# Chunk-by-chunk attention with absorbed weights read back from scratch memory, six waves beside it, and batched reads in the expert stage

### What is the reference?

```python
x = x + attn(layernorm(x))                  # 32 heads, latent of 64, rotary part of 64, causal within 128 tokens
x = x + wkv(time_decay, time_first, layernorm(x), ctx)   # a recurrence along the 128 tokens, per feature
x = x + ffn(layernorm(x))                   # 8 experts of 176, top 2 of them, plus a shared one of 704 with a sigmoid gate

# attn: q = rms(h @ q_a) @ q_b; kv = rms(c_kv) @ kv_b; out = softmax(q k^T * scale) v @ o_w
# ffn:  C = top-2 routing weights; sum_e C[t, e] * swiglu_e(x) + sigmoid(x @ Wsg) * swiglu_shared(x)
```

### What does the change do?

- Attention goes by chunk first and by head group within it (128 steps in 4 chunks of 32, no hardware loop). In chunk 0 each group's `mw` (1 MB with both parts) and `wo` (0.5 MB) are made and saved to scratch memory in HBM (`mws`, `wos`); in chunks 1 to 3 they are read back, 24 reads of each, issued by GpSimd.
- As a chunk is complete after its 32 steps, two waves run beside each of chunks 1 to 3 (six in all, each now with its parts 17, 18 and 19: transposes, row places and the scatter of rows). Two waves are left for the shared expert, whose 24 tiles now stand in 24 slots.
- The gates of the shared expert are spread for a chunk at once. The 0-filling of the scratch rows (65 DMAs) is issued before attention instead of beside it.
- The expert numbers are loaded 8 at a time. The rows for the combine have a buffer for every chunk and are all read at once.
- Buffers move accordingly (`wo` and `mw` with two group slots, four `hh`, 2 instead of 4 early pieces).

```diff
-NB = NH // HB
-BQ = NCH * BC * HB // HG
-HALVES = NCH * HB // HG
+BQ = NG * BC
+NQ = NCH * BQ
...
-WAVE_STARTS = (11, 21)
...
+WAVE_STARTS = (3, 17)
...
-MW_SLOTS = (19, 21, 25, 27)
-WO_SLOTS = (1, 5)
...
-EARLY = 4
+EARLY = 2
 NW = TOK // WT
+LATE_WAVES = NW - WAVES
 RW = D + 2
...
+AT_ONCE = 8
...
-HALF_SLOTS = 2 * 34
-TILE_SLOTS = (0, 2, 4, 6, 8, 10) + tuple(range(12, 18)) + tuple(range(20, 26)) + tuple(range(28, 34))
...
+HALF_SLOTS = 2 * TILES
...
-PE_TAILS = {0: ((0, 17), (0, 18)), 1: ((1, 16), (1, 17)), 3: ((1, 18),)}
-DVE_TAILS = {1: ((0, 18),), 4: ((1, 18),)}
-ACT_TAILS = {0: ((0, 17),), 2: ((1, 16),), 4: ((1, 17),)}
-POOL_TAILS = {2: ((0, 19),), 6: ((1, 19),)}
...
+def wave_parts(slots, c, k):
+
+    return [(WAVES * (c - 1) + i, part) for i in range(WAVES if c else 0) for part in slots.get(k - WAVE_STARTS[i], ())]
...
+        mws_d = nc.dram_tensor("mws", (NG, 2, 128, HG * 256), F32, kind="Internal").ap()
+        wos_d = nc.dram_tensor("wos", (NG, 2, 128, NP * D), F32, kind="Internal").ap()
...
+            def save_mw(grp):
+                sp.wait_ge(mwl_set, 2 * grp + 2)
+                sp.wait_ge(rot_set, 2 * grp + 2)
+                sp.dma_start(mws_d[grp:grp + 1, :, :, :].rearrange("g i p n -> p (g i) n"), f32(mw[:, grp % 2, :, :, :, :].rearrange("p l h a n -> p l (h a n)"))
+                             ).then_inc(mw_saved[grp % 2], 16)
+
+            def save_wo(grp):
+                sp.wait_ge(wol_set, grp + 1)
+                sp.dma_start(wos_d[grp:grp + 1, :, :, :].rearrange("g i p n -> p (g i) n"), f32(wo[:, grp % 2, :, :, :].rearrange("p l a n -> p l (a n)"))
+                             ).then_inc(wo_saved[grp % 2], 16)
...
+            sp.wait_ge(fill_set, 1)
+            for j in range(FILLS):
+                fill_scratch(j)
...
+            for n in range(NQ):
+                c, k = n // BQ, n % BQ
+                if n + LEAD < NQ:
+                    swap_halves(n + LEAD, n % 2)
+                if c == 0:
+                    if k % BC == 2 and k // BC + 2 < NG:
+                        grp = k // BC + 2
+                        sp.wait_ge(mw_done, 2 * grp + 2)
+                        if grp + 1 < NG:
+                            sp.wait_ge(rot_set, 2 * grp + 2)
+                            load_m(grp + 1)
+                        save_mw(grp)
+                    if k % BC == 3:
+                        sp.wait_ge(wo_done, k // BC + 1)
+                        if k // BC + 1 < NG:
+                            load_v(k // BC + 1)
+                    if k % BC == 0 and k:
+                        save_wo(k // BC - 1)
+                elif k == 0 and c == 1:
+                    save_wo(NG - 1)
+                if c == 1 and k == 0:
                     load_v_wave(0)
-                    for n in range(STAGES):
-                        load_piece(n)
...
+                for i in range(WAVES):
+                    w = WAVES * (c - 1) + i + 1
+                    if c and k == WAVE_STARTS[i] + 9 and w < NW:
+                        sp.wait_ge(wkv_done, w)
+                        load_v_wave(w)
+                if c == NCH - 1 and k in (0, 1, 6, 10):
+                    load_piece((0, 1, 6, 10).index(k))
+            for h in range(HALF_SLOTS):
+                for n in pieces_at(h):
+                    if n + STAGES < PIECES:
+                        load_piece(n + STAGES)
+                if h == 8:
+                    sp.wait_ge(wkv_done, NW - 1)
+                    load_v_wave(NW - 1)
 
...
-            for c in range(NCH + 1):
-                if c < NCH:
-                    now(sp, comb_done, c - 1)
-                    for k in range(TOPK):
-                        sp.dma_start(ysr[:, c % 2, k, :, :], ys_d[TOK * k + CH * c:TOK * k + CH * c + CH, :]
-                                     .rearrange("(b p) n -> p b n", p=128)).then_inc(ys_in[c % 2], 16)
-                if c:
-                    sp.wait_ge(comb_added, KT * c)
-                    sp.dma_start(out_d[:, :, toks(c - 1)], x[:, :, toks(c - 1)]).then_inc(out_done, 16)
+            for c in range(NCH):
+                for k in range(TOPK):
+                    sp.dma_start(ysr[:, c, k, :, :], ys_d[TOK * k + CH * c:TOK * k + CH * c + CH, :]
+                                 .rearrange("(b p) n -> p b n", p=128)).then_inc(ys_in[c], 16)
+            for c in range(NCH):
+                sp.wait_ge(comb_added, KT * (c + 1))
+                sp.dma_start(out_d[:, :, toks(c)], x[:, :, toks(c)]).then_inc(out_done, 16)
...
+            def load_mw(c, grp):
+
+                if c == 1:
+                    pool.wait_ge(mw_saved[grp % 2], 16 * (NG // 2))
+                pool.wait_ge(qp_done, BQ * c + HG * grp - HG)
+                pool.dma_start(mw[:, grp % 2, :, :, :, :].rearrange("p l h a n -> p l (h a n)"), mws_d[grp:grp + 1, :, :, :].rearrange("g i p n -> p (g i) n").bitcast(F32R)
+                             ).then_inc(mw_in[grp % 2], 16)
+
+            def load_wo(c, grp):
+
+                if c == 1:
+                    pool.wait_ge(wo_saved[grp % 2], 16 * (NG // 2))
+                pool.wait_ge(y_done, KT * (NG * c + grp - 1))
+                pool.dma_start(wo[:, grp % 2, :, :, :].rearrange("p l a n -> p l (a n)"), wos_d[grp:grp + 1, :, :, :].rearrange("g i p n -> p (g i) n").bitcast(F32R)
+                             ).then_inc(wo_in[grp % 2], 16)
+
+            for n in range(NQ):
+                c, k = n // BQ, n % BQ
...
+                ahead = n + 11
+                if ahead % BC == 0 and BQ <= ahead < NQ:
+                    load_mw(ahead // BQ, ahead % BQ // BC)
+                if c and k % BC == 0:
+                    load_wo(c, k // BC)
+                if c == 0 and k % BC == 1 and k // BC + 2 < NG:
+                    for i in range(2 * (k // BC + 2), 2 * (k // BC + 3)):
+                        rot_parts(i, i)
+                if c == NCH - 1 and k in (6, 10):
+                    low_piece((k - 6) // 4)
+                for w, part in wave_parts(POOL_SLOTS, c, k):
+                    pool_part(w, part)
 
...
+                    pe.wait_ge(mw_in[head // HG % 2], 16 * (NG // 2 * (c - 1) + head // HG // 2 + 1))
...
+            for n in range(NQ):
+                c, k = n // BQ, n % BQ
+                if n + LEAD < NQ:
+                    queries(n + LEAD)
+                if n + 1 < NQ:
+                    scores(n + 1)
+                for w, part in wave_parts(PE_SLOTS, c, k):
+                    pe_part(w, part)
+                if n:
+                    weigh_values(n - 1)
+                for m in range(KT):
+                    if k % BC == Y_SLOTS[m] and n >= BC:
+                        project_outputs(n // BC - 1, m)
+                transpose_probs(n)
+                for w, part in wave_parts(PE_END_SLOTS, c, k):
+                    pe_part(w, part)
+                if c == 0 and k % BC == 2:
+                    absorb_outputs(k // BC)
+                if c == 0 and k % BC == 0 and k // BC + 2 < NG:
+                    grp = k // BC + 2
+                    pe.wait_ge(raw_m_in, 16 * (grp + 1))
+                    pe.wait_ge(mwl_set, 2 * grp)
+                    now(pe, wol_set, grp - 2)
+                    for i in range(2):
+                        absorb_queries(2 * grp + i, bank(ABSORB_BANK)[:, 4 * KVLR * i:])
...
+            def spread_gates(c):
+
+                now(pe, sg_set, c)
+                pe.wait_ge(cw_set, WAVES * (c + 1))
+                now(pe, hrow_set, LATE_WAVES if c < 2 else NW)
+                for b in range(BC):
+                    last = mm(bank(T_BANK)[:, b * S:(b + 1) * S],
+                              sig[:, BC * c + b:BC * c + b + 1].to_broadcast([128, 128]), ident[:, :], True, True)
+                last.then_inc(sg_done, 1)
...
                 slot = h // 2
-                mine, others = half_parts(PE_HALF, PE_TAILS, h)
-                t = TILE_SLOTS.index(slot) if slot in TILE_SLOTS else None
+                mine, others = half_parts(PE_HALF, h)
+                t = slot
                 for part in mine:
                     pe_part(*part)
-                if t is not None and h % 2 == 0:
+                if h % 2 == 0:
                     c, f = t // FTS, t % FTS
                     if f == 0:
...
-                    expert[j] = pe.value_load(tabi[0:1, 1, j:j + 1], min_val=0, max_val=E - 1)
+                    if j % AT_ONCE == 0:
+                        _, values = nc.values_load_multi_w_load_instructions(
+                            tabi[0:1, 1, j:min(j + AT_ONCE, NT)], engines=[mybir.EngineType.PE], min_val=0, max_val=E - 1,
+                            skip_runtime_bounds_check_because="a sum over experts of which at most one is taken")
+                        expert.update(enumerate(values, j))
```

More of the change, by code:

```diff
@@ L265, in decoder_program @@
         wfh, wfl, hh, hl = {}, {}, {}, {}
+        combine = ExitStack()
+        ysr = sb(combine, "ysr", [128, NCH, TOPK, BC, D])
+        combine.close()
```

(201 more changed lines are left out.)

349 lines of the change are left out of this document (121 added, 228 removed).

### What did one profiled run look like?

The page is one execution under the profiler, slowest core; times in us unless marked ns, Lnnn a source line. Parts: engine busy times, 40 slices in busy tenths (PEclk is TensorE's granted clock), DMA queues, the critical chain, the costliest instruction groups (busy, mean ns, idle before and its releaser), DMA issues.

```text
span 1180.4 us, 17967 instructions
## 1 busy us (share of the span) xinstructions
PE 990.3 (84%) x5345; PEld 744.9 (63%) x5345; DVE 687.7 (58%) x1381; ACT 508.0 (43%) x1701; POOL 541.4 (46%) x493
## 2 busy tenths in 40 slices
PE   6996799999999989999998977356676678888856
PEld 3665567777777767777676755245454556677746
DVE  1345476667667766766679783566675585343421
ACT  1221255565555555555664463333343233244420
POOL 1012355555455544555757462666557354133320
PEclk8885799999999999999999998767678688899987
DMA  5001121123433433343421100121101001032334
GB/s 188 1 1 40 32 76 31 29 67 113 126 95 106 132 105 110 92 124 86 117 53 23 32 23 13 55 63 58 54 18 37 27 18 46 5 91 90 91 102 162
DMA packets 61949, 80.66 MB, mean 68 GB/s; under 512 B 9601, under 2 KB 46913, under 8 KB 61857
## 3 DMA queue, kind: packets, MB, share of 16 engines
q1 hardware_dynamic: 58448, 70.17, 21.0%
q0 software_dynamic: 3408, 9.34, 2.2%
HBM read 34.23 MB, written 28.48 MB: 53 GB/s over the span
## 4 chain that ended last, share of the span: by engine, by line
PE 47%; issue 17%; DVE 14%; POOL 12%; ACT 6%; DMA 2%; SPq 0%; DVEq 0%; POOLq 0%; ACTq 0%
PE ps L1359 42%; ACT p L1203 4%; POOL qa L613 3%; POOL p L618 3%; PE ps L1514 2%; DVE qt L824 2%; DVE nmax L830 2%; PE ps L1728 1%; DMA ysr<-ys 1%; POOL v L646 1%; DMA qs<-qt 1%; POOL actl L701 1%; POOL g L643 1%; PE ps L1748 1%; DVE pp L895 1%
## 5 line engine op out<-in xcount | busy, mean ns | idle before, releaser
L618 POOL TENSOR_TENSOR p<-p,pinv 128x512 f32<-128x512 f32 x128 | 133.3, 1041 | 253.9 <-DVE pinv L837 253.9
L1203 ACT ACTIVATE p<-ps,nmax 128x128 f32<-128x128 f32 x512 | 181.3, 367 | 110.4 <-DVE nmax L830 108.4
L613 POOL TENSOR_TENSOR qa<-qa,qs 128x512 f32<-128x512 f32 x128 | 163.9, 1281 | 36.8 <-DMA qs<-qt 36.3
L1359 PEld LDWEIGHTS ps<-ka,qa 128*128 128x128 f32 x1024 | 138.1, 196 | 3.5
L1359 PE MATMUL ps<-ka,qa 128*128 128x128 f32 x1024 | 137.0, 277 | 0.0
L821 DVE TENSOR_TENSOR qa<-ps,rope 128x512 f32<-128x512 f32 x128 | 87.7, 685 | 76.6 <-PE ps L1359 76.5
L1217 ACT ACTIVATE oTh<-ps 128x256 fp32r<-128x256 f32 x128 | 49.2, 384 | 164.7 <-PE ps L1359 164.7
L1203 ACT ACTIVATION_READ_ACCUMULATOR p<-ps,nmax 128x1 f32 x512 | 104.3, 204 | 0.0
L830 DVE TENSOR_REDUCE nmax<-ps 128x4 f32<-128x512 f32 x128 | 88.5, 692 | 6.2 <-PE ps L1359 2.4
L824 DVE TENSOR_TENSOR qt<-ps,rope 64x512 f32<-64x512 f32 x128 | 89.0, 695 | 4.0
L1514 PE MATMUL ps<-ident,p 128*128 128x128 f32 x512 | 80.8, 281 | 12.3 <-POOL p L618 10.6
(11 more groups left out here) (234 smaller groups left out, 2251.6 us busy)
## 6 DMA issues: line engine op xcount, KB each, us to landing
hs<-hrow SPq DMA_DIRECT2D x64, 258.0 KB, 2.9
qs<-qt SPq DMA_DIRECT2D x256, 64.0 KB, 2.0
raw_m<-in_head SPq DMA_DIRECT2D x8, 896.0 KB, 5.5
raw_v<-in_head SPq DMA_DIRECT2D x8, 640.0 KB, 4.7
rows<-hs SPq DMA_DIRECT2D x39, 129.0 KB, 2.0
ysr<-ys SPq DMA_DIRECT2D x8, 512.0 KB, 6.3
stage<-in_wgu SPq DMA_DIRECT2D x16, 176.0 KB, 2.5
x<-in_xT SPq DMA_DIRECT2D x4, 512.0 KB, 6.2
```

The costliest lines, as they stand in the source:

```text
L613: pool.tensor_tensor(query, query, qs[:, m % 2, :], ALU.subtract).then_inc(q_set, 1)
L618: pool.tensor_tensor(p[:, m % 2, :, :], p[:, m % 2, :, :], pinv[:, m % 2, :].unsqueeze(2).to_broadcast([128, HG, S]), ALU.mult).then_inc(s ...
L1203: last = act.activation(p[:, m % 2, hd, :], bank(S_BANK + m % 2)[:, hd * S:hd * S + S], ACT.Exp, bias=nmax[:, m % 2, hd:hd + 1], accum_out ...
L1359: return pe.matmul(out, lhsT, rhs, start=start, stop=stop, **kw)
```

### What were the times without the change?

| what | us |
|---|---|
| time of the kernel, median of 3 runs | 1183.07 |
| the profiled execution's own time | 1182.19 |
| its span in the trace | 1180.4 |
| PE / DVE / POOL / ACT busy | 990.3 / 687.7 / 541.4 / 508.0 |
| attention (first to last of the 128 steps), about | 120 to 723 |
| shared expert and six waves, about | 723 to 1013 |
| routed tiles, about | 1019 to 1142 |
| combine and output, about | 1142 to 1180 |
| moved to and from HBM | 34.23 MB read, 28.48 MB written |

### What was expected?

The prediction took attention without waves as bound by PE, DVE as nearly full beside waves, and the shared expert as mostly waiting for waves' chains. 1183 + 63 + 8 - 135 - 17 - 7 = 1095 us, range 1062 to 1135.

### Faster or slower?

Faster: a run takes 6.2% less time than it did.

The kernel after took 1110.86 us (median of 4 runs, 1109.62 to 1116.81), the kernel before 1183.13 us beside it. The ratio is 0.9385, with a 95% interval of 0.9334 to 0.9436: 6.2% faster, 72 us. The profiled execution has a span of 1108.0 us against 1180.4 us.

The account below looks back on a forecast made before the run.

Parts of the forecast that it names:

- two prices: Attention step: 4.5 us without waves, 5.5 us beside them; shared expert: about 290 us, mostly waiting for waves' chains, clock near 0.7.
- +63 us for waves: Attention: waves beside 84 steps instead of about 21, so 63 steps more at 1.0 us each.
- +8 us for the reads: Attention: 8 us allowed for GpSimd's time to issue the 48 reads and for halved queries that wait behind them.
- The price of a step: Attention: a step beside a wave takes 5.5 us instead of 4.5 us, 1.0 us more.
- put at 21 us: Attention in the kernel before: waves stood beside about 21 steps, at 1.0 us more a step.
- Absorbing the weights is the same work, only earlier: Attention: making the absorbed weights was given no time of its own in the sum.
- The shared expert, predicted -135 us: Shared expert: from about 290 us with six waves to about 155 us with two, -135 us.
- the 107 us of the prediction: Shared expert: 24 tiles of 18 matmuls at 0.25 us each, without waves, take 107 us.
- the 290 us that the prediction took: Shared expert in the kernel before, with six waves: about 290 us.
- The register loads, predicted -17 us: Routed tiles: PE idles about 0.55 us a tile around the load; 34 of 39 loads go, -17 us.
- The combine, predicted -7 us: Combine: reading its rows at once hides a transfer of 6.9 us, -7 us.
- The way to be slower that the prediction named: Attention: DVE and GpSimd make waves cost 2.7 us a step, saves delay chunk 0; about 1190 us; slower given 0.05.

### Why was the prediction right, and where its terms were off?

**The main cause.** The 72 us come mostly from the place of four waves (a wave is the recurrence, norm and routing of 256 tokens, a chain of small parts across the engines). With the new order and all other parts of the change in place, but only two waves beside attention and six beside the shared expert, the kernel took 1158.4 us; with four beside attention 1129.0 us; with six, as changed, 1110.9 us. So the move of four waves is worth 47.5 us: 18.2 us for the last two, where little else changes, and 29.4 us for the two before them, together with the packing of the 24 tiles from 34 slots into 24, which no run isolates. Beside attention those four lengthened it by 69.7 us (585.1 to 654.8), 17.4 us each; beside the shared expert they had cost 117.1 us (292.6 to 175.5), 29.3 us each; for the last two alone it is 17.3 against 26.8 us each. The chunk order with its saves and reads is what allows the move; by itself it costs and gives attention nothing (585.1 against 584.8 us). The other 25 us of the gain are the combine (8), the routed tiles with their register loads (7) and 9 to 10 us in the shared expert with the same six waves, which no run isolated.

**Why a wave is cheaper there.** Beside the shared expert PE waited for the waves: it was idle for 101.7 of 301.9 us before and for 35.6 of 175.5 us after, and it worked at a mean granted clock of 0.77, after it 0.89, between its two levels of 1.2 and 2.4 GHz. Beside attention there is other work to fill those waits: PE was idle for 18.6 of 167.6 us, and the clock stays at 0.96 to 0.98. The prediction had this as two prices, 1.0 us more for a step of attention beside waves and a shared expert that mostly waits at a low clock, and both held.

**Attention, predicted +63 us for waves and +8 us for the reads, measured +70.0 us.** The sum is right, though its two terms are off by some 5 us each in opposite directions, which is in part luck. With the reads issued by SyncE attention took 642.3 instead of 654.8 us, so on GpSimd they cost 12.5 us beside the waves and not 8, and 57.5 us are left for the waves where 63 were predicted. The price of a step was right: in chunk 1, with waves, attention took 163.2 us with SyncE's reads, and without waves 135.3 us, which is 1.0 us for each of the 28 steps that stand beside a wave. What the two waves of the kernel before had cost attention, put at 21 us, no run shows. With the reads on GpSimd it took 167.6 us, 1.15 us a step; the 17.4 us a wave above contain those issues. "Absorbing the weights is the same work, only earlier" held as well: chunk 0 grew by 15.1 us with PE's busy time up by 14.5 us, while chunks without waves took 135 us where 32 steps had taken 141.7 and 144.5. What the pair of waves does to PE is read from chunk 1 with and without it: PE's busy time is 149.0 instead of 134.7 us and its idle time 18.6 instead of 0.6 us. The idle time is mostly a wait for GpSimd's scaling of the probabilities, which has no counterpart in a chunk without waves (waits of PE in chunk 1 of the kernel after: engine, line, waited for, us in total, times, longest):

```profile
PE ps L1537 <- POOL p L630: 15.4, 13, 3.6
```

**The reads of 36 MB.** The 8 us allowed were meant for GpSimd's time to issue them and for late queries. GpSimd's part in them was more: with the same reads issued by SyncE the kernel took 1097.9 us, 12.9 us less, all of it in the chunks with waves. In chunks without waves the same reads on GpSimd left PE no idle time to win back, 0.6 of 135.3 us. The issues as the trace of the kernel after has them:

```profile
L689 POOL DMA_DIRECT2D mw<-mws x24: 742/754/950, 239.7 to 724.4; - x24
```

The Trainium skill, in "Perfetto Trace Analysis" under "DMA Instruction — SWDGE (GPSIMD)", says that such a window ends when GpSimd's processors have written the descriptors and not when the data has moved. This trace agrees: 0.75 us of window against 5.5 us to landing. The Trainium skill, in "Perfetto Trace Analysis" under "DMA Optimizations", says that spreading DMAs over the engines that can issue them may help if writing the descriptors is the bottleneck. Here it helped by 12.9 us though GpSimd was busy for 112 of 167.6 us in chunk 1 and only 12 us of that were these issues; what counted is that PE waited for GpSimd.

**The shared expert, predicted -135 us, measured -126.5 us.** The term was 8.5 us too large: the two waves left and the 24 tiles took 175.5 us and not 155. The first twelve tiles still go at the waves' pace, from 789 to 905 us, the last twelve take 51 us without a gap. 24 tiles at that rate would be 102 us, near the 107 us of the prediction. Another 9 us pass between the end of that run, at 955.4 us, and the first routed tile; the prediction's stage ended before them. That leaves 64 us for the two waves' own work on PE and the part of their chains that is not hidden, which the prediction put at 48: this is what was undersized. The old stage was, by the same cuts, 302 us and not the 290 us that the prediction took, which made the error of the difference smaller.

**The register loads, predicted -17 us, measured -7.1 us.** This is the term that was wrong by more than half. The prediction counted 34 of 39 loads as gone (at 0.55 us they are 18.7 us, not 17), as if a batch cost what one load costs. It doesn't: one number took 0.41 us, four 1.16 us, eight 2.12 us, about 0.25 us for each number more. Inside the stage 38 gaps of about 0.55 us, 21 us, became four of 1.81 to 1.97 us, 7.6 us, with 0.09 us left at each of the 34 other tiles, 3 us: 10 us saved. And the longer gap started a new loss, shown by the granted clock around one of them (windows of the kernel after):

```profile
985.80:987.80 2.00, 0.06 (x1) 0.00 (x0) 0.44 (x2) 0.56 (x2) 0.94 (x1) 1.00 0.45 132
987.80:989.40 1.60, 1.57 (x8) 1.50 (x9) 0.00 (x0) 0.00 (x0) 0.04 (x1) 0.73 0.55 162
989.40:991.00 1.60, 1.60 (x9) 1.60 (x9) 0.83 (x3) 0.70 (x2) 0.00 (x0) 0.50 0.05 13
991.00:992.50 1.50, 1.50 (x9) 1.50 (x8) 0.42 (x1) 0.81 (x2) 0.12 (x1) 0.69 0.32 88
992.50:994.00 1.50, 1.44 (x12) 1.13 (x10) 0.78 (x3) 0.92 (x3) 0.85 (x1) 1.00 0.06 25
```

PE stands still for 2 us, and in what follows the clock is at its lower level for 3.4 us. This came after three of the four gaps inside the stream. Two tiles took 6.1 us there instead of 5.0, so the three falls cost an estimated 3.5 us, and 10 less 3.5 us is near what the loads were worth: with them and the two-buffer reads of the combine put back the stage took 122.2 us, 5.7 us more than 116.5. The other 1.4 us of the 7.1 are in line with the start of the stage, where the kernel before ran at a granted clock of 0.50 for the first 9 us and the kernel after at a mean of 0.89 over the first 15.4 us. The fall of the clock never came in the run with four numbers at a time: its nine gaps inside the stage, 0.78 to 1.16 us long, add up to 8.9 us, 1.3 us more than the four long ones, and its clock was 1.00 from 980 to 1081 us; there the routed tiles took 114.0 us instead of 116.5. The Trainium skill, in "DMA: Bandwidth & Descriptors" under "Latency and other measured facts", gives a floor of about 600 ns for such a load and says that the compiler unrolls by four to spread it. Here one number took a median of 414 ns, below that floor, so the measurement decides; of the three sizes run, one, four and eight, four gave the shortest stage (122.2, 114.0 and 116.5 us).

**The combine, predicted -7 us, measured -8.8 us.** Right: with the two-buffer reads put back it took 35.2 instead of 26.9 us, and the chain after has one wait for a transfer, of 5.1 us, where it had a second of 6.9 us.

**The sum.** 1095 us was predicted, 1110.9 us measured, inside the range of 1062 to 1135. The register loads (10 us) and the shared expert (8.5 us) make the difference, less the 1.8 us that the combine gave beyond its term. The way to be slower that the prediction named, six waves that cost as much beside attention as beside the shared expert, did not come: it was 17.4 against 29.3 us a wave. Its time for that case, about 1190 us, does not follow from its own terms either: 2.7 us a step in place of 1.0, over 84 steps, adds 143 us to 1095.

### What carries over to other kernels?

A chain of small dependent parts should stand beside the work that has the most to fill its waits; cost it in both places, per chain, from a stretch with it and a stretch without it, and pay for the reordering that makes it possible if that reordering is neutral, as the reads of 36 MB were where PE was the limit. An issue of a DMA takes time on the engine that issues it (0.75 us on GpSimd here): put it on an engine that nothing waits for. When small stops are gathered into fewer, price a batch by its own length and look at the clock behind it, since a few long gaps can cost more than the same time in short ones.

### What did the runs show of the hardware that was not expected?

- The time to read numbers into PE's registers grows with their count: 0.41 us for one, 1.16 for four, 2.12 for eight.
- After gaps of 1.81 to 1.97 us in a stream of matmuls the granted clock went to 0.5 for 3.4 us in three of four cases; gaps of 0.78 to 1.16 us and of about 0.55 us in the same stream left it at 1.00 (from 980 to 1081 us with four numbers at a time, from 1030 to 1140 us in the kernel before).
- With reads of absorbed weights beside attention alone, all traffic together 129 GB/s, PE was still busy for 134.7 of 135.3 us at a clock of 1.00.
- 48 such issues cost 12.9 us in the kernel when GpSimd made them beside the waves. In a chunk of attention without waves there was no such cost: PE was idle for 0.6 us in all.
- 17 MB of zero-filling moved into the first 100 us (DMA share 1.03 from 0 to 60 us) left the start of attention where it was, 134.3 against 134.4 us.
